# A joined group for the queries ahead, one transfer for three slabs, and a new order of work in an eight-core attention block

### What is the reference?

```python
x = x + 0.5 * ffn(layernorm(x))       # token-shift FFN with a sigmoid gate and a squared relu
x = x + attn(layernorm(x))            # causal, 16 heads of 64, 2048 tokens, then w_o
x = x + 0.5 * ffn(layernorm(x))

def ffn(x, W_r, W_k, W_v, mu_r, mu_k):
    x_prev = shift(x, 1)              # the token before, zero for the first
    r = sigmoid((mu_r * x + (1 - mu_r) * x_prev) @ W_r.T)
    k = (mu_k * x + (1 - mu_k) * x_prev) @ W_k.T
    return r * (square(relu(k)) @ W_v.T)

def attn(x, w_q, w_k, w_v, w_o):
    a = softmax(mask(q @ k.T / 8))    # per head; q, k, v are x times a head's weights
    return concat_heads(a @ v) @ w_o
```

### What does the change do?

The group of the extra queries (256 columns) and the two groups of four runs and eight heads each (512 columns) become three others: a joined group of 512 columns (the 256 extra queries and the first eight heads of runs 15 and 14), runs 12 and 13 with all heads (512 columns), and the last eight heads of runs 14 and 15 (256 columns). The query buffer gets a second copy region so that each group's columns are contiguous, the mask gets one strip for both kinds of column, and the joined group's sums go to the common bank with six matmuls a unit, where the extra group used five. Slabs 1 to 3 are loaded by one transfer, issued ahead of the table and of the weights of query and key. Job 1 is scaled on VectorE and no longer on ScalarE. The projection of the queries is split in other head ranges. All the programs are new; the seven warm-up blocks (15, 2, 3, 6, 4, 3 and 11 matmuls) stand in other places.

```diff
-EXT = "ext"
 HH = H // 2
-
-
+JOINED = "joined"
 GROUPS = [(r, r + 2, 0, H) for r in range(0, NB - 4, 2)]
-GROUPS += [EXT, (NB - 4, NB, 0, HH), (NB - 4, NB, HH, H)]
-EXT_AT = GROUPS.index(EXT)
+GROUPS += [JOINED, (NB - 4, NB - 2, 0, H), (NB - 2, NB, HH, H)]
+JOINED_AT = GROUPS.index(JOINED)
+BASE = {JOINED: (NB - 2) * RUN, (NB - 2, NB, HH, H): NB * RUN}
+COLUMNS = NB * RUN + 2 * HH * OWN
+EDGES = H + RUN
+
+
+def group_base(g):
+    return BASE.get(g, g[0] * RUN)
 
 
 def group_runs(g):
-    return (0, NB) if g == EXT else g[:2]
-
-
-def run_width(g):
-
-    return H if g == EXT else (g[3] - g[2]) * OWN
+    return (0, NB) if g == JOINED else g[:2]
 
 
 def group_width(g):
-    return run_width(g) * (group_runs(g)[1] - group_runs(g)[0])
+    return GC if g == JOINED else (g[3] - g[2]) * OWN * (g[1] - g[0])
 
 
 def group_units(m):
 
-    r0, r1 = group_runs(GROUPS[m])
-    w = run_width(GROUPS[m])
-    return [(m, j, max(0, j - r0) * w, w if j >= r0 else 0) for j in range(r1)]
-
-
-UNITS = []
-for place, group in enumerate(GROUPS):
-    if place == EXT_AT + 1:
-        UNITS += [unit for pair in zip(group_units(EXT_AT), group_units(place)) for unit in pair]
-    elif group != EXT:
-        UNITS += group_units(place)
-UNITS_EDGE = [sum(edge > 0 for _, _, _, edge in UNITS[:n + 1]) for n in range(len(UNITS))]
+    g = GROUPS[m]
+    if g == JOINED:
+        half = HH * OWN
+        units = [(m, j, j * H, GC, [(j * H, (j + 1) * H, 0)]) for j in range(NB - 2)]
+        units.append((m, NB - 2, (NB - 2) * H, GC, [((NB - 2) * H, (NB - 1) * H, 0), (GC - half, GC, H)]))
+        units.append((m, NB - 1, (NB - 1) * H, GC - half, [((NB - 1) * H, GC - half, 0)]))
+        return units
+    r0, r1 = g[:2]
+    w = (g[3] - g[2]) * OWN
+    return [(m, j, max(0, j - r0) * w, (r1 - r0) * w, [((j - r0) * w, (j - r0 + 1) * w, H)] if j >= r0 else [])
+            for j in range(r1)]
+
+
+UNITS = [unit for m in range(len(GROUPS)) for unit in group_units(m)]
+UNITS_EDGE = [sum(len(edges) > 0 for _, _, _, _, edges in UNITS[:n + 1]) for n in range(len(UNITS))]
 FIRST = [min(n for n, unit in enumerate(UNITS) if unit[0] == m) for m in range(len(GROUPS))]
 LAST = [max(n for n, unit in enumerate(UNITS) if unit[0] == m) for m in range(len(GROUPS))]
 
 
 def pool_from(u):
 
-    m, _, off, _ = UNITS[u]
-    width = group_width(GROUPS[m])
-    return width - int((width - off) * POOL_SHARE) // 2 * 2
+    _, _, off, end, _ = UNITS[u]
+    return end - int((end - off) * POOL_SHARE) // 2 * 2
 
 
 def group_tiles(g):
 
-    if g == EXT:
-        return [(h, (h + 1) * HR * TB, h * HR * TB) for h in range(2)]
+    if g == JOINED:
+        return [(0, HR * TB, 0), (1, NB * TB, HR * TB), (2, NB * TB, NB * TB - OWN), (3, (NB - 1) * TB, (NB - 1) * TB - OWN)]
...
-ACT_SCALED = [1, 2, 3]
+ACT_SCALED = [2, 3]
...
-Q_USES = [(b0, b1, range(h, min(H, h + CH // (OE * (b1 - b0))))) for b0, b1 in Q_BLOCKS
-          for h in range(0, H, CH // (OE * (b1 - b0)))]
+Q_HEADS = [range(0, 3), range(3, 6), range(6, 8), range(8, 11), range(11, 14), range(14, 16)]
+Q_USES = [(b0, b1, heads) for b0, b1 in Q_BLOCKS for heads in Q_HEADS]
...
-        warm T1 K R T1 V K R V T1 G G T2 warm T1 T2 K Q Q Q Q warm Q Q warm piece piece R piece piece piece
-        V piece warm piece R K piece piece row V row scores scores piece piece M scores piece piece scores
...
-        scores av oproj scores scores av scores oproj av av av av av av oproj oproj oproj oproj T1 warm K R
-        warm T1 V K R V
...
+        warm warm T1 K R V T1 T1 K R V warm T1 G G warm K R T2 V T2 R Q Q Q Q warm Q K Q T2 piece piece V
+        piece piece M piece piece warm M piece warm piece piece T2 piece piece row Q piece row Q piece
...
+        av scores av scores scores av scores av av av av av oproj oproj oproj oproj T1 R K T1 V K R V
...
     "dve": """
-        stats.a scale.a stats.a valid stats.a shift stats.a shift shift update stats.b update stats.b
+        stats.a scale.a stats.a valid stats.a scale.a shift stats.a update shift stats.b mix update stats.b
...
+            nh = len(heads)
             hs = slice(heads[0], heads[-1] + 1)
-            bank = ps[:, q_bank(n), 0:len(heads) * (b1 - b0) * OE].rearrange(
-                "c (h r p) -> c h r p", h=len(heads), p=OE)
-            to = main[:, b0 * RUN:b1 * RUN].rearrange("c (r h p) -> c h r p", h=H, p=OWN)[:, hs, :, :]
-            to_ext = ext[:, b0 * H:b1 * H].rearrange("c (r h) -> c h r", h=H)[:, hs, :]
-            return (to, bank[:, :, :, 1:]), (to_ext, bank[:, :, :, 0])
+            bank = ps[:, q_bank(n), 0:nh * (b1 - b0) * OE].rearrange("c (h r p) -> c h r p", h=nh, p=OE)
+            whole = min(b1, NB - 2)
+            rows = main[:, b0 * RUN:whole * RUN].rearrange("c (r h p) -> c h r p", h=H, p=OWN)[:, hs, :, :]
+            parts = [(rows, bank[:, :, 0:whole - b0, 1:])]
+            if b1 == NB and heads[0] < HH:
+                for place, r in enumerate((NB - 1, NB - 2)):
+                    at = group_base(JOINED) + (place + 2) * HH * OWN
+                    last = main[:, at:at + HH * OWN].rearrange("c (h p) -> c h p", p=OWN)[:, hs, :]
+                    parts.append((last, bank[:, :, r - b0, 1:]))
+            elif b1 == NB:
+                last = main[:, NB * RUN:COLUMNS].rearrange("c (r h p) -> c h r p", h=HH, p=OWN)
+                parts.append((last[:, heads[0] - HH:heads[-1] + 1 - HH, :, :], bank[:, :, NB - 2 - b0:, 1:]))
+            base = group_base(JOINED)
+            ext = main[:, base + b0 * H:base + b1 * H].rearrange("c (r h) -> c h r", h=H)[:, hs, :]
+            return parts + [(ext, bank[:, :, :, 0])]
...
+            sp.dma_start(xk[:, KEY_BLOCKS[1][0]:, :], x_slab[:, KEY_BLOCKS[1][0]:, :]).then_inc(d_x[1], 16)
             sp.dma_start(tab[:, :], table).then_inc(d_tab, 16)
-            slab(1)
             sp.dma_start(wqk[:, :, :, :], w_qk).then_inc(d_qk, 16)
-            for job in KEY_JOBS[2:]:
-                slab(job)
             sp.dma_start(wvo[:, :, :, :], w_vo).then_inc(d_vo, 16)
...
-                    width = group_width(GROUPS[m])
-                    high, low = [part[:, off // run_width(GROUPS[m]):, :] for part in columns(m)]
-                    to = by_run(bank[:, off:width], m)
+                    at = at_columns(m, off, end)
                     keys = slice(j * TB, (j + 1) * TB)
-                    pe.matmul(to, xh[:, keys], high, start=True, stop=False)
-                    pe.matmul(to, xl[:, keys], high, start=False, stop=False)
-                    pe.matmul(to, xh[:, keys], low, start=False, stop=True).then_inc(s_sc, 1)
+                    pe.matmul(bank[:, off:end], xh[:, keys], qh[:, at], start=True, stop=False)
+                    pe.matmul(bank[:, off:end], xl[:, keys], qh[:, at], start=False, stop=False)
+                    pe.matmul(bank[:, off:end], xh[:, keys], ql[:, at], start=False, stop=True).then_inc(s_sc, 1)
                 elif step == "av":
 
...
-                    width = group_width(GROUPS[m])
-                    to = ps[:, z_bank(m), off:width]
-                    if GROUPS[m] == EXT:
-
-                        pe.wait_ge(s_pd, n + 1)
-                        pe.wait_ge(s_pp, n + 1)
-                        both = ps[:, z_bank(m), :].rearrange("c (two q) -> c two q", two=2)[:, :, off:width]
-                        pe.matmul(both, vh[:, j, :], p_parts[:, :, n % NP, off:width], start=n == FIRST[m], stop=False)
-                        pe.matmul(to, vl[:, j, :], ph[:, n % NP, off:width], start=False, stop=n == LAST[m])\
-                            .then_inc(s_av, 1)
-                        continue
-                    pe.matmul(to, vh[:, j, :], ph[:, n % NP, off:width], start=n == FIRST[m], stop=False)
-                    pe.matmul(to, vl[:, j, :], ph[:, n % NP, off:width], start=False, stop=False)
+                    to = ps[:, Z_BANK, off:end]
+                    pe.matmul(to, vh[:, j, :], ph[:, n % NP, off:end], start=n == FIRST[m], stop=False)
+                    pe.matmul(to, vl[:, j, :], ph[:, n % NP, off:end], start=False, stop=False)
                     pe.wait_ge(s_pd, n + 1)
                     pe.wait_ge(s_pp, n + 1)
-                    pe.matmul(to, vh[:, j, :], pl[:, n % NP, off:width], start=False, stop=n == LAST[m])\
+                    pe.matmul(to, vh[:, j, :], pl[:, n % NP, off:end], start=False, stop=n == LAST[m])\
                         .then_inc(s_av, 1)
                 elif step == "oproj":
 
@@ -636,7 +609,7 @@
...
-                    if g == EXT:
-
+                    if g == JOINED:
+
+                        act.wait_ge(s_mask, 2)
                         act.activation(ze[:, :, :].rearrange("c h r -> c r h"),
-                                       ps[:, z_bank(n), NB * H:2 * NB * H].rearrange("c (r h) -> c r h", h=H), ACT.Copy)\
-                            .then_inc(s_z_low, 1)
+                                       ps[:, Z_BANK, 0:NB * H].rearrange("c (r h) -> c r h", h=H), ACT.Copy)
```

(96 more changed lines are left out.)

115 lines of the change are left out of this document (34 added, 81 removed).

### Where does the old version spend its time?

The page is one execution under the profiler, slowest core; times in us unless marked ns, Lnnn a source line. Parts: engine busy times, 40 slices in busy tenths (PEclk is TensorE's granted clock), DMA queues, the critical chain, the costliest instruction groups (busy, mean ns, idle before and its releaser), DMA issues.

```text
span 209.3 us, 3920 instructions; the slowest of 8 cores (205.5 to 209.3 us)
## 1 busy us (share of the span) xinstructions
PE 189.1 (90%) x1037; PEld 148.1 (71%) x1037; DVE 161.8 (77%) x479; ACT 121.4 (58%) x290; POOL 82.5 (39%) x141
## 2 busy tenths in 40 slices
PE   7555976888969999999999999999999999999993
PEld 2244765565648888888877868888888887768952
DVE  1237588689999999999999898987678556579762
ACT  3308586614758766848635936586676693943322
POOL 2228566310651314433353463244433553622510
PEclk9995899999999999999999999999999999999999
DMA  4890000000000000000000000000000000000001
GB/s 90 156 354 39 0 5 2 0 2 3 0 2 12 5 0 0 3 7 10 0 4 0 0 0 0 5 0 2 3 0 0 4 0 2 2 3 0 0 0 28
DMA packets 2208, 3.88 MB, mean 19 GB/s; under 512 B 734, under 2 KB 1420, under 8 KB 1932
## 3 DMA queue, kind: packets, MB, share of 16 engines
q1 hardware_dynamic: 2188, 3.63, 6.6%
HBM read 3.35 MB, written 0.13 MB: 17 GB/s over the span
## 4 chain that ended last, share of the span: by engine, by line
PE 65%; DVE 17%; issue 7%; DMA 5%; POOL 2%; ACT 1%; SPq 1%; POOLq 0%; DVEq 0%; ACTq 0%
PE ps L604 7%; PE ps L605 7%; PE ps L606 7%; PE ps L578 7%; PE ps L625 7%; PE ps L626 6%; PE ps L629 6%; DMA xk<-x_slab 5%; PE ps L643 4%; PE ps L566 4%; DVE most L877 4%; DVE p_parts L907 2%; DVE ps L874 2%; PE ps L520 2%; DVE bn L790 2%
## 5 line engine op out<-in xcount | busy, mean ns | idle before, releaser
L1018 POOL TENSOR_TENSOR p_parts<-prob,p_parts 128x192 fp32r<-128x192 f32 (+16 forms) x90 | 53.4, 599 | 82.8 <-ACT p_parts L751 82.3
L750 ACT ACTIVATE prob<-ps 128x512 f32<-128x512 f32 (+16 forms) x90 | 46.8, 520 | 42.4 <-DVE ps L895 11.4
L877 DVE TENSOR_REDUCE most<-ps 128x1 f32<-128x512 f32 (+3 forms) x86 | 51.0, 611 | 3.1 <-PE ps L578 1.5
L907 DVE TENSOR_TENSOR p_parts<-prob,p_parts 128x320 fp32r<-128x320 f32 (+16 forms) x90 | 44.2, 516 | 7.8 <-ACT p_parts L751 7.7
L751 ACT ACTIVATE p_parts<-ps 128x512 fp32r<-128x512 f32 (+16 forms) x90 | 46.6, 518 | 0.0
L604 PE MATMUL ps<-qh,xh 128*128 128x512 f32 (+1 forms) x74 | 29.5, 399 | 0.0
L625 PE MATMUL ps<-p_parts,vh 128*128 128x512 f32 (+1 forms) x74 | 29.5, 398 | 0.0
L626 PE MATMUL ps<-p_parts,vl 128*128 128x512 f32 (+1 forms) x74 | 28.1, 379 | 0.0
L629 PE MATMUL ps<-p_parts,vh 128*128 128x512 f32 (+1 forms) x74 | 27.9, 377 | 0.0
L606 PE MATMUL ps<-ql,xh 128*128 128x512 f32 (+1 forms) x74 | 27.8, 376 | 0.0
L605 PE MATMUL ps<-qh,xl 128*128 128x512 f32 (+1 forms) x74 | 27.8, 376 | 0.0
(11 more groups left out here) (135 smaller groups left out, 311.5 us busy)
## 6 DMA issues: line engine op xcount, KB each, us to landing
xk<-x_slab SPq DMA_DIRECT2D x4, 256.0 KB, 9.7
wqk<-w_qk SPq DMA_DIRECT2D x1, 1024.0 KB, 10.8
wvo<-w_vo SPq DMA_DIRECT2D x1, 1024.0 KB, 11.6
xo<-xk SPq DMA_DIRECT2D x16, 8.0 KB
wf<-w_ffn SPq DMA_DIRECT2D x1, 192.0 KB, 4.0
y<-xo SPq DMA_DIRECT2D x2, 64.0 KB, 2.0
qh<-mrow SPq DMA_DIRECT2D x7, 2.0 KB
xe<-xk SPq DMA_DIRECT2D x4, 2.0 KB
```

Of the source, the lines that this page charges most:

```text
L750: act.activation(prob[whole], bank, ACT.Exp, scale=SCALE)
L877: dve.tensor_reduce(most[:, m % 2, tile, part:part + 1], ps[:, mx_bank((step, n)), 0:keys], AX.X, ALU.max).then_inc(s_rd, 1)
L907: dve.tensor_tensor(pl[tile], prob[whole], ph[tile].bitcast(F32), ALU.subtract).then_inc(s_pd, 1)
L1018: pool.tensor_tensor(pl[tile], prob[whole], ph[tile].bitcast(F32), ALU.subtract).then_inc(s_pp, 1)
```

### How fast was the old version?

| | |
|---|---|
| median of 3 executions | 211.38 us (211.36 to 212.28) |
| the profiled execution, span of the slowest core | 209.3 us |
| spans of the 8 cores | 205.5 to 209.3 us |
| TensorE matmuls | 189.1 us busy, 90% |
| VectorE | 161.8 us, 77% |
| ScalarE | 121.4 us, 58% |
| GpSimd | 82.5 us, 39% |
| by engine in the chain of waits that ended last | TensorE 65%, VectorE 17%, issue 7%, DMA 5% |
| mean granted TensorE clock, the two dies | 0.992 and 0.982 |
| warm-up matmuls (L492) | 44, 12.7 us |

### Faster or slower?

The kernel now needs 4.7% less time.

The kernel after takes 201.83 us (median of 4 executions, 200.78 to 202.7) against 211.83 us for the kernel before (median of 4; 211.38 without the one at 225.4). The ratio is 0.9527, 95% interval 0.9463 to 0.9591: 10.0 us less, where 4.4 us were forecast (by the medians 211.38 and 201.83 it is 9.6 us). In some executions of these kernels, two or four cores show a granted clock of 0.83 to 0.86 and take about 15 us longer; such executions, and such cores, are left out of all ratios and comparisons that follow.

A forecast was written before the change was run, and what follows sets the result against it. TensorE, busy 132.16 of 135 us from 60 to 195 us, was taken as the bound, with VectorE close behind. The sum was 211.4 - 3.0 - 1.0 - 0.4 = 207.0 us, expected between 203.8 and 210.6 us.

The forecast's parts named there:

- the two mechanisms: Regrouped columns of the last units avoid the narrow-matmul floor, 3.0 us; slabs 1 to 3 land earlier at the start, 1.0 us.
- The start: Ahead of job 1's first transpose: it begins near 16.2 instead of 18.05 us; 1.0 of that 1.8 us is kept.
- The landing of the joined slabs: At the start: slabs 1 to 3, as one transfer, land at about 12.5 us, estimated between 10.5 and 15.
- nearly half of the 1.8 us: At the start: fourteen moved warm-up matmuls and other waits leave 1.0 us of the 1.8 us gain.
- VectorE's queue: At the start: slab 2's statistics, starting at 14.98 us, precede job 1's step; TensorE idles 4.52 us until 18.05 us.
- The floor of narrow matmuls: Last units: 17,024 columns regrouped, not reduced; fewer narrow matmuls cost 91.9 instead of 94.9 us, 3.0 us less.
- term for the joined group: Last units: the joined group, at a mean of 400 columns and about 344 ns a matmul, costs 32.6 us.
- The warm-up matmuls as the way to a slower kernel: At the start: slabs land no earlier than 15 us, fourteen warm-ups cost 5.4 us, giving 213.4 us; slower had chance 0.09.
- the narrower last group: At the end: last units 256 columns wide shorten their exponentials and the last eviction, 0.4 us.

### Why was the prediction wrong?

The direction, the two mechanisms and the steady stretch as the place where matmul time counts were right; the size was half of what came: 4.4 us forecast, 10.0 us measured, and 201.83 us lies outside the range of 203.8 to 210.6 us.

In what follows the kernel is cut at three events: the first transpose of job 1 on TensorE; the end of the 18th value unit, up to which TensorE has the same attention work to do before and after; and the end of the last value unit. What lies between the last two is the steady stretch, what lies behind is the tail.

The main cause of the outcome is two gains of about the same size that add up, at opposite ends of the kernel. The joined transfer of slabs 1 to 3 alone took 3.8 us off the kernel before (ratio 0.9821). The new groups of query columns, with the new order of work behind the 18th value unit, alone took 3.4 us off (ratio 0.9841). The rest of the 10.0 us comes with the new order ahead of that unit: about 1.5 us there and another 1.0 us in the stretch behind it, by an estimate from single stretches.

- **The start, forecast at 1.0 us, gave 5.2 us up to the 18th value unit of the slowest core. This is the step that failed.** It failed twice. The landing of the joined slabs was taken as 12.5 us, near the middle of two bounds; it was 9.4 us, where 1.2 MB stood ahead of its end instead of 2.0 MB (the first slab, the feed-forward weights, slab 1, a megabyte of attention weights and slab 2). The transpose of job 1 moved from 18.05 to 14.75 us, by 3.3 us and not 1.8. Then nearly half of the 1.8 us was written off to fourteen more warm-up matmuls in the start and to later waits, and no row showed such a loss: with the transfer alone the steady stretch stayed at 104 us and the whole gain arrived. The Trainium skill, DMA: Bandwidth & Descriptors, section Queues, rings and completion order, says that each DMA engine takes a ring's descriptors in order; the landing at 14.98 us behind the attention weights and at 9.4 us ahead of them agree with that.
- **The new order of the front was priced at nothing.** The sum had no term for it, but 1.9 of the 5.2 us lie between the transpose and the 18th value unit. The clock explains little of that: at the same granted clock of 0.98 this stretch took 73.7 to 74.7 us on six cores before (mean 74.3) and 72.7 to 73.2 us on five cores after (mean 72.8), 1.5 us less. Together with the joined transfer, the new order brought the 18th value unit to 85.7 us on a core at full clock; with the transfer alone it came at 87.2 and 87.3 us on such cores. What the order and the scaling on VectorE give each was not tried apart.
- **The core was not weighed.** The time is that of the slowest core. Before, the same transpose started anywhere from 14.8 to 18.1 us on the eight cores, and the spans were 205.5 to 209.3 us. After, they are 197.2 to 199.3 us. Put back into the new kernel, the four transfers made the best core 1.1 us slower (198.3 us) and the slowest of the cores compared 4.9 us slower (204.2 us), 1.9 us of it ahead of the transpose and the rest at a lower clock behind it.
- **VectorE's queue was named as what held job 1: its list puts the statistics of slab 2 ahead of the step that job 1 needs.** That was only half of it. With that step moved ahead and the transfers left alone, the transpose came at 15.5 us instead of 18.05, but the kernel took 210.63 and 211.41 us against 211.0 to 211.9, at most 0.7 us less than the median of the kernel before. On the slowest core the stretch behind the transpose grew from 74.6 to 77.4 us, 0.6 us of it idle time and 2.2 us matmul time at a lower clock. The order of the queue gave a part of the wait back on some cores; the earlier landing gave 3.8 us.
- **The floor of narrow matmuls, forecast at 3.0 us, was nearly the right size by a wrong ruler.** The sum used mean durations (392 ns for 512 columns, 282 ns for 256), and those overlap. Its term for the joined group was also off: the mean is 384 columns and not 400, and 96 matmuls at 344 ns are 33.0 us and not 32.6; at the 336 ns of 384 columns they are 32.3 us. By the spacing of the starts, 0.233, 0.12 and 0.11 us for 512, 256 and 128 columns, and 0.18 as the mean of the joined group's widths, the same sum gives an estimate of 50.7 us before and 47.6 us after, 3.1 us. TensorE's busy time in the steady stretch in fact fell by 3.7 us with the old front and 4.0 us with the new one. The Trainium skill, Trainium Kernel Development and Optimization, section Performance Expectations, warns of matmul busy time for this reason, that matmuls are pipelined; this trace agrees, with 392 ns of duration at a spacing of 233 ns.
- **Waits in the steady stretch were not in the sum.** TensorE waited 1.0 us there before, 0.8 us of it for VectorE's maxima. The wait was 0.8 us with the new groups alone, 0.5 us with the new front and the joined transfer alone, and none with all of them; the stretch took 104.0 us before, then 100.1, 103.1 and 99.0 us. Neither half removes the wait.
- **The warm-up matmuls as the way to a slower kernel** did not come true. Fourteen more of them stand in the front, and the front is shorter all the same. They may even help there, which the prediction did not weigh. In the four traces with the old order of the front, 14 of 32 cores ran a part of job 0's matmuls at the lower clock level (its first four of 512 columns took 3.0 to 3.8 us instead of 1.96). In the four with the new order, with 17 and not 15 warm-up matmuls ahead of them, 1 of 32 did. No run changes these warm-up matmuls alone, so the cause is not shown. The cost of moving them is in the tail: the last matmuls run at the lower clock level, a group of four takes 1.19 us instead of 0.68, and the tail takes 12.74 us where it takes 12.18 with them put back. Against the 12.62 us of before, something else thus gave 0.44 us, close to the 0.4 us forecast for the narrower last group, and the missing warm-ups took 0.56 us. That the narrower group is what gave it was not tried by itself.

The terms of the slowest core are then 3.3 + 1.9 + 5.0 - 0.1 = 10.0 us in its spans (rounded). What stays open is how the regrouping and the new order behind the 18th value unit share the 5.0 us of the steady stretch, since they were not tried apart. The terms of the start hold for one core: stretches at the lower clock, which differ from core to core, move the time ahead of the steady stretch by up to 3.7 us.

### What carries over to other kernels?

Follow one wait to the transfer behind it and count the bytes that are queued ahead of that transfer's end: here reordering what waits gained at most 0.7 us, reordering the queue 3.8 us. When the metric is the slowest core, look at the same event on all cores before a gain at the start is discounted, and at the granted clock of each before two of them are compared. Cost a matmul by the spacing of starts and not by its duration, and fill narrow ones up to the width at which the spacing begins to grow, here about 256 columns.

### What did the runs show of the hardware?

The steady stretch, from the 18th value unit to the last, repeats to 0.1 us over eight cores and over kernels that share it (103.9 to 104.1 us, 98.97 to 99.04 us), while the stretch ahead of it varies by up to 3.7 us on one and the same kernel (the kernel after with warm-up matmuls put back in its tail: 71.35 to 75.01 us). The difference is the granted clock: 1.00 on the core with 71.35 us and 0.93 on the core with 75.01 us, with nearly equal idle time of TensorE (5.2 and 4.9 us).

In the three places read here the clock fell to its lower level, 0.50 of full speed or 1.2 GHz, behind idle time of TensorE. This is the slowest core of the kernel after (length, busy time of TensorE, its weight loads, VectorE, ScalarE and GpSimd, granted clock, DMA share, GB/s):

```profile
40.60:43.25 2.65, 0.73 (x12) 0.69 (x13) 2.52 (x7) 0.00 (x0) 0.00 (x0) 1.00 0.02 6
43.25:46.67 3.42, 3.42 (x19) 1.78 (x17) 1.85 (x11) 1.60 (x3) 0.00 (x0) 0.50 0.00 0
46.67:50.00 3.33, 3.33 (x27) 1.93 (x26) 2.63 (x10) 1.09 (x2) 1.26 (x2) 1.00 0.00 0
```

An idle time of 1.92 us ended at 42.59 us there. Core 6 had 1.93 us idle at the same place and kept a clock of 1.00, so that the same idle time brings the clock down on one core and not on another. On the slowest core of the kernel before, TensorE idled from 13.5 us until job 1's transpose at 18.05 us, and the clock was 0.50 from 15.76 to 22.58 us.

In the tail it was the same: with TensorE idle for 1.93 us ahead of them, the last matmuls ran at a granted clock of 0.50 from 193.44 us on, and a group of four took 1.19 us. It took 0.68 us at 1.00, when warm-up matmuls filled that wait.

A matmul with its weight load has a spacing of 0.11 us at 128 columns and 0.12 us at 256; above that it grows with the width, to 0.175 us at 384 and 0.233 us at 512. The Trainium skill, TensorE: Matmul & The Clock Gate, section Back-to-back issue gap, says that this spacing is set by the weight load and the matmul together, with about 81 ns at 128 columns and 131 ns at 512 in a sustained stream, and gives about 216 ns as the isolated gap at 512 columns. This trace has 110 and 233 ns at a granted clock of 1.00, so it agrees with neither sustained figure, and the measured ones decide; the isolated gap is the nearer.
